# Householder loop of an eigensolver: an unscaled next row, merged VectorE operations, and another order of TensorE's products

## The edit

The product `y` is made from the column divided by the norm (`xunit`, made on GpSimd), and the next row is taken from the product's PSUM bank without ScalarE's scaled copy `y_scaled`; the rows so carry a factor from step to step, which five operations take out of the diagonal and the off-diagonal after the loop. Pairs of one-column operations on VectorE become operations on two columns (`turn` and `s2m`; `ab` and `off`; the two shares of the reciprocal), the reciprocal is of one column, and a step holds 19 operations in place of 22. On TensorE the identity product stands ahead of Q's product, 8 filler products stand ahead of the first step, and the first 32 steps have 3 filler products in the middle in place of 2. Six small fills are added ahead of the loop.

```diff
 WARM_COLUMNS = 256
+WARM_MIDDLE, WARM_LATE, LONG_ROWS = 2, 3, 32
 WARM_TAIL, WARM_END, WARM_LAST = 12, 4, 12
...
+    facts, parts = sb("one_s2_norm_nbeta", [N, 4]), sb("alpha_turn_s2m_zero", [N, 4])
+    s2, norm, nbeta = facts[:, 1:2], facts[:, 2:3], facts[:, 3:4]
+    alpha = parts[:, 0:1]
+    if_masked, shares = sb("if_masked", [N, 2]), sb("shares", [N, 2])
     vcols = [sb("v_column_even", [N, 1]), sb("v_column_odd", [N, 1])]
     rowx = [sb("row_even", [N, N]), sb("row_odd", [N, N])]
-    mat, ys = mats[0], sb("y_scaled", [N, N])
+    mat = mats[0]
     junk, junk_x, junk_y = (sb(n, [N, N]) for n in ("junk", "junk_x", "junk_y"))
     nudges = sb("nudges", [N, N + 1])
-    pivot_pair, pair_inv = sb("off_and_ab", [N, 2, N]), sb("off_and_ab_inv", [N, 2])
+    pivot_pair, inv_row, unscale = sb("ab_and_off", [N, 2, N]), sb("norm_inv_row", [N, N]), sb("unscale", [N, N])
     q_add = sb("q_add", [N, N])
...
                 pool.wait_ge(hh["x"], n)
-                G.tensor_tensor(c["alpha"][:, :], rowx[j % 2][:, j + 1:j + 2], nudges[:, N:N + 1], ALU.add)
+                G.tensor_tensor(alpha, rowx[j % 2][:, j + 1:j + 2], nudges[:, N:N + 1], ALU.add)
                 pool.wait_ge(hh["xsum"], n)
...
+                pool.wait_ge(hh["inv"], n)
+                pool.wait_ge(hh["xcol"], n)
+                G.tensor_tensor(c["xunit"][:, :], c["xcol"][:, :], inv_row[:, j:j + 1], ALU.mult).then_inc(hh["xunit"], 1)
                 pool.wait_ge(hh["nbeta"], n)
-                pool.wait_ge(hh["xcol"], n)
-                G.tensor_tensor(rowx[j % 2][:, j + 1:j + 2], c["alpha"][:, :], c["nbeta"][:, :], ALU.add).then_inc(hh["v0"], 1)
+                G.tensor_tensor(rowx[j % 2][:, j + 1:j + 2], alpha, nbeta, ALU.add).then_inc(hh["v0"], 1)
                 if j:
...
                 pool.wait_ge(hh["rcp"], n)
-                G.tensor_tensor(c["vcn"][:, :], vcols[j % 2][:, :], pair_inv[:, 1:2], ALU.mult).then_inc(hh["vcn"], 1)
+                G.tensor_tensor(c["vcn"][:, :], vcols[j % 2][:, :], c["iab"][:, :], ALU.mult).then_inc(hh["vcn"], 1)
             turn_q(STEPS - 1)
...
                 .then_inc(hh["first"], 1)
+            warm(8)
             for j in range(STEPS):
...
                     pe.wait_ge(hh["mat"], j)
-                pe.wait_ge(hh["xcol"], n)
-                nc.tensor.matmul(ps_y[0:N, 0:N], c["xcol"][:, 0:1].to_broadcast([N, N]), mat[:, 0:N],
+                pe.wait_ge(hh["xunit"], n)
+                nc.tensor.matmul(ps_y[0:N, 0:N], c["xunit"][:, 0:1].to_broadcast([N, N]), mat[:, 0:N],
                                  start=True, stop=True).then_inc(hh["y"], 1)
...
+                nc.tensor.matmul(ps_m[0:N, 0:N], ident[0:N, 0:N], mat[:, 0:N], start=True, stop=False)
...
-                nc.tensor.matmul(ps_m[0:N, 0:N], ident[0:N, 0:N], mat[:, 0:N], start=True, stop=False)
-                warm(2)
+                warm(WARM_MIDDLE if j >= LONG_ROWS else WARM_MIDDLE + 1)
                 pe.wait_ge(hh["u"], n)
...
                 nc.tensor.matmul(ps_m[0:N, 0:N], u_row[:, :], vn_row[:, 0:N], start=False, stop=True).then_inc(hh["upd"], 1)
-                warm(3)
+                warm(WARM_LATE)
...
                 act.wait_ge(hh["sq"], j + 1)
-                A(c["norm"][:, :], c["s2"][:, :], ACT.Sqrt, bias=keep.half_power[0:N, 4:5]).then_inc(hh["norm"], 1)
+                A(norm, s2, ACT.Sqrt, bias=keep.half_power[0:N, 4:5]).then_inc(hh["norm"], 1)
...
-                act.wait_ge(hh["vy"], n)
-                A(ys[:, rest], ps_y[0:N, rest], ACT.Copy, scale=pair_inv[:, 0:1]).then_inc(hh["ys"], 1)
-                A(vn_row[:, rest], rowx[j % 2][0:1, rest], ACT.Copy, scale=pair_inv[0:1, 1:2]).then_inc(hh["vn"], 1)
+                act.wait_ge(hh["rcp"], n)
+                act.wait_ge(hh["v0"], n)
+                A(vn_row[:, rest], rowx[j % 2][0:1, rest], ACT.Copy, scale=c["iab"][0:1, 0:1]).then_inc(hh["vn"], 1)
                 if j + 1 < STEPS:
...
             V.memset(vn_row[:, :], 0.0)
+            V.memset(rowx[1][:, :], 0.0)
             V.memset(idle[:, :], 0.0)
...
             V.memset(nudges[:, N:N + 1], NUDGE)
+            V.memset(facts[:, 0:1], 1.0)
+            V.memset(parts[:, 3:4], 0.0)
+            V.memset(if_masked[:, 0:1], -2.0)
+            V.memset(if_masked[:, 1:2], HUGE)
+            V.memset(unscale[:, 0:1], 1.0)
             V.memset(junk[:, 0:1], 0.0).then_inc(hh["begin"], 1)
...
                 first = x[:, j + 1:j + 2]
-                off, ab = pivot_pair[:, 0, j:j + 1], pivot_pair[:, 1, j:j + 1]
+                ab, ab_and_off = pivot_pair[:, 0, j:j + 1], pivot_pair[:, :, j]
...
                 V.scalar_tensor_tensor(junk[:, rest], x[:, rest], 1.0, x[:, rest], ALU.mult, ALU.mult,
-                                       accum_out=c["s2"][:, :]).then_inc(hh["sq"], 1)
+                                       accum_out=s2).then_inc(hh["sq"], 1)
                 V.scalar_tensor_tensor(junk_x[:, rest], x[:, rest], 1.0, ident[0:N, rest], ALU.mult, ALU.mult,
...
                 dve.wait_ge(hh["sq"], n)
-                V.scalar_tensor_tensor(c["mask"][:, :], first, first, c["s2"][:, :], ALU.mult, ALU.is_ge)
+                V.scalar_tensor_tensor(c["mask"][:, :], first, first, s2, ALU.mult, ALU.is_ge).then_inc(hh["mask"], 1)
                 dve.wait_ge(hh["sign"], n)
-                V.tensor_tensor(c["s2sign"][:, :], c["s2"][:, :], c["sign"][:, :], ALU.mult).then_inc(hh["s2sign"], 1)
+                V.tensor_tensor(c["s2sign"][:, :], s2, c["sign"][:, :], ALU.mult).then_inc(hh["s2sign"], 1)
                 dve.wait_ge(hh["norm"], n)
-                V.reciprocal(c["inv"][:, :], c["norm"][:, :])
-                V.tensor_tensor(c["nsign"][:, :], c["norm"][:, :], c["sign"][:, :], ALU.mult).then_inc(hh["nsign"], 1)
-                dve.wait_ge(hh["s2sign"], n)
-                V.tensor_scalar(c["turn"][:, :], c["mask"][:, :], -2.0, 1.0, ALU.mult, ALU.add)
-                V.scalar_tensor_tensor(c["s2m"][:, :], c["mask"][:, :], HUGE, c["s2"][:, :], ALU.mult, ALU.add)
+                V.reciprocal(inv_row[:, j:j + 1], norm).then_inc(hh["inv"], 1)
+                V.tensor_tensor(c["nsign"][:, :], norm, c["sign"][:, :], ALU.mult).then_inc(hh["nsign"], 1)
+                dve.wait_ge(hh["mask"], n)
+                V.scalar_tensor_tensor(parts[:, 1:3], if_masked[:, :], c["mask"][:, 0:1], facts[:, 0:2],
+                                       ALU.mult, ALU.add).then_inc(hh["turn"], 1)
+                dve.wait_ge(hh["inv"], n)
                 dve.wait_ge(hh["nsign"], n)
-                V.scalar_tensor_tensor(c["nbeta"][:, :], c["s2sign"][:, :], c["inv"][:, 0:1], c["nsign"][:, :],
+                V.scalar_tensor_tensor(nbeta, c["s2sign"][:, :], inv_row[:, j:j + 1], c["nsign"][:, :],
                                        ALU.mult, ALU.add).then_inc(hh["nbeta"], 1)
...
                 dve.wait_ge(hh["xcol"], n)
-                V.scalar_tensor_tensor(vcols[j % 2][:, :], ident[0:N, j + 1:j + 2], c["nbeta"][:, 0:1], c["xcol"][:, :],
+                V.scalar_tensor_tensor(vcols[j % 2][:, :], ident[0:N, j + 1:j + 2], nbeta, c["xcol"][:, :],
                                        ALU.mult, ALU.add).then_inc(hh["vcol"], 1)
-                V.scalar_tensor_tensor(ab, c["alpha"][:, :], c["nbeta"][:, 0:1], c["s2m"][:, :],
-                                       ALU.mult, ALU.add)
-                V.tensor_tensor(off, c["turn"][:, :], c["nbeta"][:, :], ALU.mult).then_inc(hh["off"], 1)
-                dve.wait_ge(hh["off"], n)
-                V.reciprocal(pair_inv[:, :], pivot_pair[:, :, j]).then_inc(hh["rcp"], 1)
+                dve.wait_ge(hh["turn"], n)
+                V.scalar_tensor_tensor(ab_and_off, parts[:, 0:2], nbeta, parts[:, 2:4], ALU.mult, ALU.add)\
+                    .then_inc(hh["ab"], 1)
+                dve.wait_ge(hh["ab"], n)
+                V.reciprocal(c["iab"][:, :], ab).then_inc(hh["rcp"], 1)
                 dve.wait_ge(hh["y"], n)
...
                 dve.wait_ge(hh["rcp"], n)
-                V.tensor_tensor(c["cs"][:, :], pair_inv[:, 1:2], pair_inv[:, 0:1], ALU.mult).then_inc(hh["cs"], 1)
-                V.scalar_tensor_tensor(c["half"][:, :], pair_inv[:, 1:2], 0.5, c["nbeta"][:, :], ALU.mult, ALU.mult)
+                V.tensor_scalar(shares[:, :], facts[:, 2:4], c["iab"][:, 0:1], 0.5, ALU.mult, ALU.mult)\
+                    .then_inc(hh["shares"], 1)
+                dve.wait_ge(hh["shares"], n)
                 dve.wait_ge(hh["vy"], n)
-                V.scalar_tensor_tensor(c["vyh"][:, :], c["vy"][:, :], 0.5, pair_inv[:, 1:2], ALU.mult, ALU.mult).then_inc(hh["vyh"], 1)
-                dve.wait_ge(hh["cs"], n)
-                V.tensor_tensor(c["nt"][:, :], c["vy"][:, :], c["cs"][:, :], ALU.mult).then_inc(hh["nt"], 1)
+                V.tensor_tensor(c["vyh"][:, :], c["vy"][:, :], shares[:, 0:1], ALU.mult).then_inc(hh["vyh"], 1)
+                V.tensor_tensor(c["gain"][:, :], c["vy"][:, :], c["iab"][:, :], ALU.mult).then_inc(hh["gain"], 1)
```

(32 more changed lines are left out.)

## The program it belongs to

```python
def _L0_gnn_ref(features, A, ...):
    degv = A.sum(axis=0) + A.sum(axis=1) - jnp.diagonal(A)
    dinv = degv ** (-0.5)
    Ln = dinv[:, None] * (jnp.diag(degv) - A) * dinv[None, :]
    _, U = jnp.linalg.eigh(Ln)                       # 120 x 120
    agg = jnp.einsum('vn,bvd->bnd', U, features)     # B x 120 x 512
    out = jax.nn.relu(agg @ W1 + b1) @ W2 + b2
    ...                                              # attention over pooled columns, batch norm
    z = w_y + out
    return jnp.einsum('nv,bvd->bnd', U, z) + z

h = jnp.maximum(_layernorm(x), 0.0)
x = x + _L0_gnn_ref(h, adj, ...)
h = jnp.maximum(_layernorm(x), 0.0)
x = x + _L1_gnn_ref(h, adj, ...)                     # two causal graphs from projections of h, mixed
```

## Baseline

| | |
|---|---|
| time, median of 2 runs | 875.48 us (874.81 to 876.15) |
| profiled execution: time, span of its slowest core | 868.15 us, 866.0 us |
| spans of cores 0 to 7 | 864.1, 862.3, 865.8, 860.5, 866.0, 860.4, 862.9, 864.7 us |
| granted clock of cores 0 to 7 | 0.931, 0.938, 0.926, 0.942, 0.925, 0.941, 0.928, 0.928 |
| busy: TensorE, VectorE, ScalarE, GpSimd | 726.8, 654.8, 335.4, 207.5 us |
| first and last start of the 118 `u_row` operations | 36.5 and 359.8 us |

### Its profile

One profiled execution on the slowest core, in us unless ns is written; L12 is line 12 of the kernel. 1 busy time (PEld: TensorE's weight loads), 2 busy tenths in 40 slices (PEclk: granted clock), 3 DMA queues, 4 the chain that ended last, 5 costly groups with the idle time before them and its releaser, 6 DMA issues. The chain is left out here.

```text
span 865.8 us, 15354 instructions; the slowest of 8 cores (860.4 to 866.0 us)
## 1 busy us (share of the span) xinstructions
PE 726.8 (84%) x3862; PEld 515.9 (60%) x3862; DVE 654.8 (76%) x4403; ACT 335.4 (39%) x1065; POOL 207.5 (24%) x715
## 2 busy tenths in 40 slices
PE   0599999999999999755668528879999999999797
PEld 0367666666777777535453414547776776676485
DVE  1588999999999999896999985655467367547515
ACT  0244444444444444436263501334334334333421
POOL 0244555555444444323131100000000000000000
PEclk9977999999999999877769756999999999999999
DMA  8500000000000000001110003000002000200101
GB/s 161 119 2 2 2 2 2 2 3 2 1 2 2 2 3 2 2 1 48 42 57 2 0 1 92 1 0 1 1 1 79 12 2 1 92 1 1 45 1 46
DMA packets 11218, 18.04 MB, mean 21 GB/s; under 512 B 2441, under 2 KB 3075, under 8 KB 11131
## 3 DMA queue, kind: packets, MB, share of 16 engines
q1 hardware_dynamic: 11131, 17.07, 7.7%
HBM read 13.14 MB, written 3.93 MB: 20 GB/s over the span
## 5 line engine op out<-in xcount | busy, mean ns | idle before, releaser
L63 PE MATMUL hh_warm<-idle 128*128 128x256 bf16 x610 | 111.5, 285 | 21.8 <-DVE junk L312 21.8
L63 PEld LDWEIGHTS hh_warm<-idle 128*128 128x128 bf16 x610 | 52.0, 101 | 39.5 <-DVE junk L312 22.0
L678 DVE SCALAR_TENSOR_TENSOR pivot_table<-q_inv,fold_noff,pivot_table 120x12 f32<-120x12 f32 (+1 forms) x354 | 68.7, 236 | 0.0
L291 ACT ACTIVATE y_scaled<-hh_y,off_and_ab_inv 120x119 f32<-120x119 f32 (+58 forms) x118 | 36.7, 311 | 75.5 <-DVE junk_y L373 75.5
L272 PE MATMUL hh_matrix<-u_row,vn_row 1*120 1x120 f32 x236 | 56.5, 320 | 9.1 <-DVE u_row L393 5.9
L1442 POOL TENSOR_TENSOR rs<-ve,half_power 120x1 f32<-120x1 f32 x16 | 8.8, 548 | 227.0 <-DVE ve L1782 227.0
L673 DVE RECIPROCAL q_inv<-pivot_table 120x12 f32<-120x12 f32 (+1 forms) x354 | 59.5, 209 | 0.1
L283 ACT ACTIVATE hh_c_norm<-hh_c_s,half_power 120x1 f32<-120x1 f32 x118 | 34.8, 295 | 60.5 <-DVE junk L339 60.5
L272 PEld LDWEIGHTS hh_matrix<-u_row,vn_row 1*120 1x120 f32 x236 | 34.2, 183 | 40.1 <-DVE u_row L393 40.1
L256 PE MATMUL hh_y<-mat_a,hh_c_xcol 120*120 120x120 f32 x236 | 56.0, 320 | 1.2 <-POOL hh_c_xcol L227 1.2
L219 POOL TENSOR_TENSOR qt<-qt,q_add 120x120 f32<-120x120 f32 x118 | 52.9, 448 | 15.7 <-ACT q_add L301 8.9
(11 more groups left out here) (452 smaller groups left out, 2075.0 us busy)
## 6 DMA issues: line engine op xcount, KB each, us to landing
front_x<-in_x SPq DMA_DIRECT2D x1, 3840.0 KB, 24.8
x<-in_x SPq DMA_DIRECT2D x16, 240.0 KB, 4.3
out<-x SPq DMA_DIRECT2D x16, 240.0 KB, 2.6
raw<-in_L_gnn_W_lang SPq DMA_DIRECT2D x1, 1024.0 KB, 7.8
raw<-in_L_gnn_W_grav SPq DMA_DIRECT2D x1, 1024.0 KB, 5.3
raw<-in_L_gnn_W_O SPq DMA_DIRECT2D x1, 1024.0 KB, 5.3
raw<-in_L_gnn_W_V SPq DMA_DIRECT2D x1, 1024.0 KB, 7.8
w<-in_L_gnn_W SPq DMA_DIRECT2D x2, 256.0 KB, 25.0
```

The costliest lines, as they stand in the source:

```text
L63: nc.tensor.matmul(bank[:, 0:WARM_COLUMNS], idle[:, 0:P], idle[:, 0:WARM_COLUMNS], start=True, stop=True)
L291: A(ys[:, rest], ps_y[0:N, rest], ACT.Copy, scale=pair_inv[:, 0:1]).then_inc(hh["ys"], 1)
L678: V.scalar_tensor_tensor(table[:, i, part[g]], qinv[g][:, 0:per], fold_e2[:, i - 1:i], table[:, i, part[g]], ALU.mult, ALU.add).then_inc(s ...
```

## Expected

The prediction took the dependent circle from `junk_y` over `u_row` and `hh_y` to bound the loop's steps. Loop 4 us plus ends 1 us, minus 4 us for the clock, gave about no change: 876 us, range 864 to 886.

## Timing with the edit

Run time went up by 1.5%.

The changed kernel took 886.04 us (median of 12 runs, 883.98 to 922.55) against 875.48 us before (median of 10 runs, 867.21 to 886.8). The medians lie 10.6 us apart. The ratio, taken over the fast executions alone, is 1.0154, with a 95% interval of 1.0107 to 1.0202: slower by 1.1% to 2.0%.

The account below looks back on a forecast made before the run.

Parts of the forecast that it names:

- the clock's credit: Whole kernel: filling TensorE's idle stretch keeps the slowest core's clock, about 5.5 us at three chances in four, so 4 us.
- The way from `junk_y` over `u_row`, the matrix update and `hh_y` to the next `junk_y` sets the step: Householder loop, middle step: this dependent way bounds it, 2.67 us from `junk_y` to `junk_y`.
- `shares` puts `u_row` off by 0.05 us per step: Between `junk_y` and `u_row`: `vyh` waits for `shares`, expected to last 0.15 to 0.20 us; `u_row` comes 0.05 us later.
- In the long rows the lighter step cancels it: Early loop steps: VectorE is nearly the limit, its lighter step cancels the delay; some 80 shorter steps add 4 us.
- The removed scaled copy and the fewer operations return nothing inside the circle: Loop step: the copy ended too near the operation ahead of the next row; most removed VectorE work stands beside the circle.
- the circle: Middle loop step: `junk_y`, `u_row`, outer products and matrix copy, `hh_y`, next `junk_y`; 2.67 us around.
- The 8 filler products hold the clock: Ahead of the loop's first product: they fill TensorE's 1.18 us idle stretch and keep the slowest core's clock, worth 4 us.
- The loop's ends: At the ends of the Householder loop: the change adds about 1 us.
- The other side: Householder loop: VectorE's order sets most steps, 0.15 us return in each of 118, 852 us; over 2% faster, chance 0.07.

## Review

### Why the prediction was wrong

A step of the loop runs from `junk_y`, the VectorE operation that reads the product `hh_y`, over the small operation `vyh` to `u_row`, and from there to the next `hh_y` and `junk_y`. The main cause of the slowdown is one VectorE operation, the two-column `shares`, on whose result `vyh` has to wait. It stands behind `junk_y` and moves `vyh` from 0.29 to 0.41 us behind `junk_y`, `u_row` from 0.83 to 0.92, and the step from 2.67 to 2.76 us. Over the loop, on cores at full clock, that is 318.4 against 328.7 us. Put alone into the kernel before it made the loop 330.8 us and the ratio of times 1.0197; taken out of the changed kernel, with the factor of the norm left out of `u_row`, it left a loop of 311.2 us.

The forecast was +5 us for the loop and its ends and -4 us for the clock. The loop cost 10.3 us, and the clock's credit did not reach the time; the medians rose by 10.6 us. Step by step:

- *The way from `junk_y` over `u_row`, the matrix update and `hh_y` to the next `junk_y` sets the step.* Right in that what stands between `junk_y` and `u_row` costs the step in full: with `shares` alone put into the kernel before, `u_row` came 0.11 us later and the step grew by 0.12 us. Behind `u_row`, however, VectorE's own operations take as long as the update and `hh_y`, and in most steps they end last, by a few hundredths of a microsecond: in 79 of 97 steps of the kernel before `junk_y` starts 0.08 or 0.09 us behind the reciprocal ahead of it.
- *`shares` puts `u_row` off by 0.05 us per step.* Right in place and sign, too small in size: 0.09 us. The operation starts 0.15 us behind `junk_y` and lasted 0.23 us, not 0.15 to 0.20, and `vyh` starts 0.03 us behind its end, at 0.41 us; with the old one-column operations put back `vyh` starts at 0.26 us. The second wait of `vyh`, for the result of `junk_y`, adds nothing that shows: with the old operations back, and that one wait alone, `vyh` starts 0.04 us behind the end of `junk_y`.
- *In the long rows the lighter step cancels it, so 80 steps count and the sum is 4 us.* This step failed. With rows of 110 to 112 elements the step went from 2.92 to 3.00 us, and the way from `u_row` to `junk_y` took 1.96 us in both kernels, so the lighter step returned nothing. Over the whole loop it is 0.088 us per step, 10.3 us in place of 4.
- *The removed scaled copy and the fewer operations return nothing inside the circle.* Off by 0.06 us per step: with the old one-column operations back, `u_row` starts 0.77 us behind `junk_y`, and the loop is 7.2 us shorter than before. `shares` took 17.5 us from that, which leaves the 10.3.
- *The 8 filler products hold the clock, worth 4 us.* The clock was held: TensorE idles 0.22 us on core 4 ahead of the first product in place of 1.18, and the clock from 37 to 66 us is 1.00 on all eight cores, in place of 0.53 on core 4; core 4's loop grew by 5.1 us (323.3 to 328.4) where an undisturbed core's grew by 10.3. That the 8 products alone do it was not run, since a third filler product in each of the first 32 steps came with them; and with no added fillers and the same idle stretch, some cores kept 1.00 too (3 and 5 of the kernel before). The credit did not reach the time, since the slowest core was another: cores 4 and 5 ran at 0.80 and 0.81 from 540 to 570 us and ended at 883.1 and 882.7 us, the other six at 868.9 to 872.0. The median of before, 875.48 us, lies among executions with such a pair too: those of the kernel before at 874 to 876 us have a pair at 871 to 875 us, and those at 868 to 869 us have none. The forecast read its credit on an execution of 868.15 us, which had none.
- *The loop's ends add 1 us.* Nothing of it shows: 505.7 us behind the last `u_row` before, 505.6 after.
- *The other side, VectorE's order sets most steps and 0.15 us return in each.* The first half holds, as said above; the second does not. VectorE's way from `u_row` to `junk_y` kept its 1.84 us in a middle step, with three operations fewer: from `u_row` to `nbeta` it grew from 1.03 to 1.09 us, and from `nbeta` to `junk_y` it fell from 0.81 to 0.75.

### What to carry to other kernels

Three pairs of small operations were merged here, and one merger paid. With `ab` and `off` in one operation the way from `nbeta` to the reciprocal fell from 0.72 to 0.66 us. With `turn` and `s2m` in one, and a wait more ahead of `nbeta`, the way from the reciprocal of the norm to `nbeta` grew from 0.27 to 0.32 us. The merger into `shares` cost most: one result was wanted at once and the other a little later, and the merged operation was longer and had to be waited for, in a step with no slack behind `junk_y`. Count an operation in a dependent circle from its start to the start of the operation that waits for it (0.26 us for `shares`), not by its duration or its number alone. Put waits that are long fulfilled ahead of an operation beside the circle: one such wait cost 0.08 us a step where it stood ahead of `vyh`, and nothing one operation earlier. Where two ways end within a few hundredths of a microsecond of each other, as here, shortening one of them returns little.

### What the runs showed of the hardware that was not expected

A second wait ahead of a VectorE operation cost 0.08 us though its semaphore had been raised long before: in the changed kernel with half the norm made early by ScalarE, `vyh` started 0.34 us behind `junk_y` with two waits of its own and 0.26 with one of them moved an operation ahead, 9.3 us over the loop. The cost depends on the place: moved ahead of `half`, the same wait cost nothing, and in the changed kernel itself `vyh` has two waits and starts 0.03 us behind the end of `shares`. With the 0.08 us `vyh` started 0.03 us behind the end of `half`, the operation ahead of it (202.10 and 202.13 us); without them it started before `half` had ended (201.18 and 201.14 us). Why stays open. The Trainium skill, in "Perfetto Trace Analysis", section "Identifying Dependency Chains", says that an instruction with waits on several engines may have further semaphore instructions put ahead of it. The rows of the trace list no such instruction, so no run here shows whether one took the 0.08 us.
